# Mixture-of-experts up projections that contract 128 + 64 rows, and filler matmuls placed anew

## What was changed

The second layer norm of m1 and m3 (numbers 3 and 7) cuts the 192 channels into 128 and 64. The 64 are written twice side by side, so that the second transpose puts them on partitions 0 to 63 and again on 64 to 127. An up matmul over 128 rows goes to the full array; the remaining 64 rows of `w1` lie on partitions 0 to 63 and those of `w2` on 64 to 127 of one weight tile, and their matmuls alternate between the two halves of the array's rows, each into its own PSUM bank. The weights take 3 instead of 4 columns' worth of space a partition, on 128 partitions instead of 96; their bytes are the same. The slots of m1 become smaller, and with them the counts of finished experts on which the loads of the soft mixture's weights wait. The router contracts 128 + 64 too. The table of fillers changes at the Haar transform, at several layer norms and in the attentions a1 and a3.

```diff
 WARM = {
-    "start": 8, "tokenizer": (3, 3, 3, 2, 3, 1),
-    "norm": (14, 7, 7, 7, 9, 7, 9, 7), "turned": (1, 1, 2, 2, 2, 2, 2, 2),
+    "start": 8, "haar": 6, "tokenizer": (3, 3, 3, 2, 3, 1),
+    "norm": (19, 7, 7, 8, 11, 7, 9, 8), "turned": (1, 1, 2, 3, 2, 2, 2, 2),
     "rwkv": 20,
-    "copies": {"a1": 3, "a2": 3, "a3": 5}, "scores": {"a1": 0, "a2": 0, "a3": 1}, "softmax": {"a1": 2, "a2": 4, "a3": 5},
+    "copies": {"a1": 3, "a2": 3, "a3": 5}, "scores": {"a1": (0, 0, 0, 0), "a2": (0, 0, 0, 0), "a3": (0, 3, 0, 1)}, "softmax": {"a1": 4, "a2": 4, "a3": 5},
...
                 pe.matmul(ps[:, 2 + m2, 0:3 * NC], haar, folds[:, m2, :, :], start=True, stop=True)\
                     .then_inc(S["haar_mm"], 1)
+            stay_warm(pe, WARM["haar"], 4)
...
             for half in range(2):
-                cols = slice(half * DH, half * DH + DH)
-                v.tensor_scalar(xn[:, cols], h[:, cols], mv[:, 0:1], rstd[:, :], ALU.subtract, ALU.mult)\
-                    .then_inc(S["ln_xn"], 1)
+                if n not in PACKED:
+                    cols = slice(half * DH, half * DH + DH)
+                    out, x = xn[:, cols], h[:, cols]
+                elif half == 0:
+                    out, x = xn[:, 0:128], h[:, 0:128]
+                else:
+                    out = xn[:, 128:256].rearrange("p (a n) -> p a n", a=2)
+                    x = h[:, 128:D].unsqueeze(1).to_broadcast([128, 2, 64])
+                v.tensor_scalar(out, x, mv[:, 0:1], rstd[:, :], ALU.subtract, ALU.mult).then_inc(S["ln_xn"], 1)
...
+        PACKED = (3, 7)
...
-                size = 4 * rows_ * nc_ + nc_ * D
+                size = 3 * rows_ * nc_ + nc_ * D
...
+                x = tok(xm[:, 0, :])[:, :, 0:T]
                 for w in range(2):
                     for m4 in range(nc_):
-                        for k in range(2):
-                            m = pe.matmul(ps[0:rows_, 2 * (e % 2) + w, NT * m4:NT * m4 + NT],
-                                          up[:, w, k, rows_ * m4:rows_ * m4 + rows_], tok(xt[:, k, :])[:, :, 0:T],
-                                          start=k == 0, stop=k == 1)
-                    m.then_inc(c.sems["hid_mm"], 1)
+                        pe.matmul(ps[0:rows_, 2 * (e % 2) + w, NT * m4:NT * m4 + NT],
+                                  up[:, w, rows_ * m4:rows_ * m4 + rows_], x, start=m4 == 0, stop=False)
+                for m4 in range(nc_):
+                    for w in range(2):
+                        at = slice(64 * w, 64 * w + 64)
+                        m = pe.matmul(ps[0:rows_, 2 * (e % 2) + w, NT * m4:NT * m4 + NT],
+                                      up[at, 2, rows_ * m4:rows_ * m4 + rows_], tok(xm[at, 1, :])[:, :, 0:T],
+                                      start=False, stop=m4 == nc_ - 1)
+                        if m4 == nc_ - 1:
+                            m.then_inc(c.sems["hid_mm"], 1)
```

More of the change, by code:

```diff
@@ L57 @@
 SPLIT_W = 4992
-M1_W = 2816
-BIG_W = 8 * M1_W
+M1_W = 2304
+BIG_W = 20480
 WARM = {
-    "start": 8, "tokenizer": (3, 3, 3, 2, 3, 1),
-    "norm": (14, 7, 7, 7, 9, 7, 9, 7), "turned": (1, 1, 2, 2, 2, 2, 2, 2),
+    "start": 8, "haar": 6, "tokenizer": (3, 3, 3, 2, 3, 1),
+    "norm": (19, 7, 7, 8, 11, 7, 9, 8), "turned": (1, 1, 2, 3, 2, 2, 2, 2),
     "rwkv": 20,
-    "copies": {"a1": 3, "a2": 3, "a3": 5}, "scores": {"a1": 0, "a2": 0, "a3": 1}, "softmax": {"a1": 2, "a2": 4, "a3": 5},
+    "copies": {"a1": 3, "a2": 3, "a3": 5}, "scores": {"a1": (0, 0, 0, 0), "a2": (0, 0, 0, 0), "a3": (0, 3, 0, 1)}, "softmax": {"a1": 4, "a2": 4, "a3": 5},
     "turn": {"a2": 3, "a3": 3}, "weigh": {"a1": 0, "a2": 0, "a3": 2},
@@ L115, in vit_tower @@
         h = sb("h", 128, D)
-        xn = sb("xn", 128, D)
+        xn = sb("xn", 128, 256)
         XT = NX + 4
@@ L127, in vit_tower @@
         inb = sb("inb", 128, 6)
-        wrouter = sb("wrouter", DH, 2, 17)
+        wrouter = sb("wrouter", 128, 2, 17)
         cmask = sb("cmask", 128, T)
@@ L140, in vit_tower @@
         xt = xt_store[0:DH, :, 1:1 + NX]
+        xm = sb("xm", 128, 2, NX)
         xt97 = xt_store[:, :, 1:1 + NX]
@@ L465, in tokenizer_dve @@
             v.wait_ge(S["ln_stat"], 1)
-            link(v.scalar_tensor_tensor(xn[:, :], h[:, :], mv[:, 0:1], ln_scale[:, :], ALU.subtract, ALU.mult))
+            link(v.scalar_tensor_tensor(xn[:, 0:D], h[:, :], mv[:, 0:1], ln_scale[:, :], ALU.subtract, ALU.mult))
             v.wait_ge(S["ln_std"], 1)
             link(v.reciprocal(rstd[:, :], std[:, :]))
-            link(v.scalar_tensor_tensor(h[:, :], xn[:, :], rstd[:, :], ln_shift[:, :], ALU.mult, ALU.add))
+            link(v.scalar_tensor_tensor(h[:, :], xn[:, 0:D], rstd[:, :], ln_shift[:, :], ALU.mult, ALU.add))
         def statistics_dve(v, x):
@@ L502, in normalize_act @@
                 act.wait_ge(S["ln_tp"], 2 * n + 1)
-                act.activation(xt[:, 0, :], ps[0:DH, 6, 0:NX], ACT.Copy).then_inc(S["ln_xt"], 1)
+                if n in PACKED:
+                    act.activation(xm[:, 0, :], ps[:, 6, 0:NX], ACT.Copy).then_inc(S["ln_xt"], 1)
+                else:
+                    act.activation(xt[:, 0, :], ps[0:DH, 6, 0:NX], ACT.Copy).then_inc(S["ln_xt"], 1)
                 load_table(act, then)
@@ L511, in layernorm_dve @@
             v.wait_ge(S["ln_tp"], 2 * n + 2)
-            v.tensor_copy(xt[:, 1, :], ps[0:DH, 7, 0:NX]).then_inc(S["ln_xt"], 1)
+            if n in PACKED:
+                v.tensor_copy(xm[:, 1, :], ps[:, 7, 0:NX]).then_inc(S["ln_xt"], 1)
+            else:
+                v.tensor_copy(xt[:, 1, :], ps[0:DH, 7, 0:NX]).then_inc(S["ln_xt"], 1)
             xt_ready(v, n)
@@ L518, in layernorm_pe @@
                 pe.wait_ge(S["ln_xn"], 2 * n + 1 + half)
-                pe.transpose(ps[0:DH, 6 + half, 0:NX], xn[:, half * DH:half * DH + DH], ident[:, :])\
-                    .then_inc(S["ln_tp"], 1)
+                if n not in PACKED:
+                    m = pe.transpose(ps[0:DH, 6 + half, 0:NX], xn[:, half * DH:half * DH + DH], ident[:, :])
+                else:
+                    m = pe.transpose(ps[:, 6 + half, 0:NX], xn[:, 128 * half:128 * half + 128], ident[:, :])
+                m.then_inc(S["ln_tp"], 1)
             if n < 2:
@@ L761, in attn_pe @@
                 m.then_inc(c.sems["s_mm"], 1)
-                stay_warm(pe, WARM["scores"][c.tag], 3)
+                stay_warm(pe, WARM["scores"][c.tag][g], 3)
             for par in range(2):
@@ L1034, in __init__ @@
                 self.n, self.tag, self.col0, self.nr = n, tag, col0, nr
-                size = 4 * rows_ * nc_ + nc_ * D
-                self.routed = [(rows_, nc_, cut(big_w, base + size * e, 2, 2, rows_ * nc_, rows=DH),
-                                cut(big_w, base + size * e + 4 * rows_ * nc_, nc_, D, rows=rows_), e) for e in range(8)]
+                size = 3 * rows_ * nc_ + nc_ * D
+                self.routed = [(rows_, nc_, cut(big_w, base + size * e, 3, rows_ * nc_),
+                                cut(big_w, base + size * e + 3 * rows_ * nc_, nc_, D, rows=rows_), e) for e in range(8)]
                 self.experts = self.routed
                 if shared:
-                    up = cut(attn_w, SHARED_W, 2, 2, 768, rows=DH)
-                    down = cut(attn_w, SHARED_W + 4 * 768, 6, D)
-                    self.experts = [(128, 3, up[:, :, :, 384 * i:384 * i + 384], down[:, 3 * i:3 * i + 3, :], 8)
+                    up = cut(attn_w, SHARED_W, 3, 768)
+                    down = cut(attn_w, SHARED_W + 3 * 768, 6, D)
+                    self.experts = [(128, 3, up[:, :, 384 * i:384 * i + 384], down[:, 3 * i:3 * i + 3, :], 8)
                                     for i in range(2)] + self.routed
@@ L1057, in vit_tower @@
         SHARED_W = 2304
-        A3_END = SHARED_W + 4 * 768 + 6 * D
+        A3_END = SHARED_W + 3 * 768 + 6 * D
         assert A3_END <= ATTN_W
@@ L1067, in moe_pe @@
             for k in range(2):
-                m = pe.matmul(ps[:, 6, 0:c.nr], xt[:, k, :], wrouter[:, k, c.col0:c.col0 + c.nr], start=k == 0, stop=k == 1)
+                at = slice(0, 128 >> k)
+                m = pe.matmul(ps[:, 6, 0:c.nr], xm[at, k, :], wrouter[at, k, c.col0:c.col0 + c.nr], start=k == 0, stop=k == 1)
             m.then_inc(c.sems["r_mm"], 1)
@@ L1601, in _ @@
             attention_weights(att3)
-            up, down = cut(attn_w, SHARED_W, 2, 2, 768, rows=DH), cut(attn_w, SHARED_W + 4 * 768, 6, D)
+            up, down = cut(attn_w, SHARED_W, 3, 768), cut(attn_w, SHARED_W + 3 * 768, 6, D)
             sp.dma_start(up, a["m3_shared_up"]).then_inc(moe3.loaded[0], 16)
@@ L1760, in lay_out @@
     o["inb"] = sq["L0_ffn_in_bias"].reshape(6, 128).T
-    o["wrouter"] = weights(np.concatenate([sq["L1_ffn_router_w"], sq["L3_ffn_router_w"], sq["L3_ffn_sg_w"]], 1), DH)
+    router = np.concatenate([sq["L1_ffn_router_w"], sq["L3_ffn_router_w"], sq["L3_ffn_sg_w"]], 1)
+    o["wrouter"] = np.stack([router[:128], np.concatenate([router[128:], np.zeros_like(router[128:])])], 1)
```

(2 more changed lines are left out.)

## What the kernel has to compute

```python
x = layernorm(h)                              # 192 channels a token
p = softmax(x @ router_w + router_b)          # 8 experts; m3: top 2, m1: top 1
# m1: 8 experts, 192 -> 512 -> 192
# m3: 8 routed experts, 192 -> 192 -> 192, and a shared one, 192 -> 768 -> 192, with a sigmoid gate
y_e = (silu(x @ w1[e]) * (x @ w2[e])) @ w3[e]
h = h + sum_e gate_e * y_e
```

## Where the time went without the edit

| | before |
|---|---|
| time, median of 3 runs | 263.5 us (262.53 to 264.04) |
| the profiled execution: time, span of its slowest core | 264.3 us, 262.4 us (core 7) |
| spans of the other seven cores | 251.5 to 255.1 us |
| mean granted clock, core 7, the others | 0.952, 0.976 to 0.992 |
| PE, weight loads (PEld), DVE, ACT busy on core 7 | 92%, 74%, 47%, 38% of the span |
| chain that ended last: PE, DVE, ACT, DMA | 71%, 17%, 4%, 3% |
| up projections (L1080), down projections (L1094) in that chain | 19%, 7% |

### Profiler output for the unedited kernel

How to read it: one execution, slowest core, us unless ns; L and a number is a source line. 1 busy time by engine, 2 the same in 40 slices (tenths; PEclk the granted TensorE clock), 3 DMA queues, 4 the chain that set the end, 5 groups by cost and what they waited for, 6 DMA issues and landing times.

```text
span 262.4 us, 4608 instructions; the slowest of 8 cores (251.5 to 262.4 us)
## 1 busy us (share of the span) xinstructions
PE 241.4 (92%) x1849; PEld 193.4 (74%) x1849; DVE 122.8 (47%) x339; ACT 99.3 (38%) x195; POOL 57.1 (22%) x76
## 2 busy tenths in 40 slices
PE   7899969799788999999989999799999899999994
PEld 3877547478576999999958656587868557759994
DVE  3848748621965311212243437978262352444632
ACT  4532335263375400010331655695173312464112
POOL 6996942000003000086000001651000010000000
PEclk9999979999979658999999999999999999799998
DMA  6999999999700924679279249100000000000000
GB/s 156 245 254 245 245 237 235 237 242 243 197 0 2 273 88 111 191 194 265 87 192 275 78 115 248 44 2 0 2 0 1 1 0 2 2 0 0 2 0 12
DMA packets 9189, 31.01 MB, mean 118 GB/s; under 512 B 1760, under 2 KB 3084, under 8 KB 8208
## 3 DMA queue, kind: packets, MB, share of 16 engines
q1 hardware_dynamic: 9024, 30.13, 45.2%
q10 hardware_dynamic: 144, 0.59, 0.9%
HBM read 30.64 MB, written 0.08 MB: 117 GB/s over the span
## 4 chain that ended last, share of the span: by engine, by line
PE 71%; DVE 17%; ACT 4%; DMA 3%; issue 3%; SPq 1%; DVEq 0%; ACTq 0%
PE ps L1080 19%; PE ps L1094 7%; PE ps L741 5%; PE ps L182 5%; PE ps L1303 4%; PE ps L1323 3%; DMA early<-in_pl_w 3%; PE ps L541 2%; PE ps L1292 2%; DVE xn L494 2%; DVE early L400 2%; PE ps L1293 2%; PE ps L766 2%; PE ps L519 2%; PE ps L777 1%
## 5 line engine op out<-in xcount | busy, mean ns | idle before, releaser
L182 PE MATMUL ps<-idle 128*128 128x512 bf16 x173 | 47.0, 399 | 1.3 <-POOL idle L1613 1.3
L1080 PE MATMUL ps<-xt_store,big_w 96*128 96x102 f32 (+1 forms) x384 | 47.9, 288 | 0.0
L1080 PEld LDWEIGHTS ps<-xt_store,big_w 96*128 96x128 f32 (+1 forms) x384 | 47.6, 203 | 0.0
L182 PEld LDWEIGHTS ps<-idle 128*128 128x128 bf16 x173 | 17.6, 104 | 16.1 <-issue 2.9
L177 ACT ACT_TABLE_LOAD x21 | 26.9, 1283 | 1.1 <-PEq L1827 0.7
L1107 ACT ACTIVATE early<-ps 128x408 f32<-128x408 f32 (+2 forms) x18 | 7.6, 422 | 51.2 <-PE ps L1080 51.1
L1166 DVE TENSOR_TENSOR ht<-early,ps 128x408 f32<-128x408 f32 (+2 forms) x18 | 8.5, 471 | 37.0 <-PE ps L1080 37.0
L1383 POOL CAST soft_w_high<-big_w 97x1536 fp32r<-97x1536 f32 x4 | 5.9, 1463 | 71.7 <-PE ps L1281 45.1
L1094 PE MATMUL ps<-big_w,ht 128*128 128x192 f32 (+1 forms) x96 | 19.1, 340 | 0.0
L1094 PEld LDWEIGHTS ps<-big_w,ht 128*128 128x128 f32 (+1 forms) x96 | 16.1, 199 | 0.1
L382 POOL TENSOR_SCALAR early<-ident,vec 96x96 f32<-96x96 f32 x27 | 14.3, 544 | 1.8 <-DMA ident<-in_ident 1.8
(11 more groups left out here) (244 smaller groups left out, 415.0 us busy)
## 6 DMA issues: line engine op xcount, KB each, us to landing
big_w<-in_m_up SPq DMA_DIRECT2D x8, 768.0 KB, 30.6
big_w<-in_soft_w SPq DMA_DIRECT2D x8, 576.0 KB
big_w<-in_m_down SPq DMA_DIRECT2D x8, 384.0 KB, 30.3
big_w<-in_m_up SPq DMA_DIRECT2D x8, 288.0 KB, 6.1
attn_w<-in_a_k SPq DMA_DIRECT2D x2, 576.0 KB, 12.2
big_w<-in_m_down SPq DMA_DIRECT2D x8, 144.0 KB, 7.6
attn_w<-in_m_shared_up SPq DMA_DIRECT2D x1, 1152.0 KB, 9.2
rows<-in_rows SPq DMA_DIRECT2D x1, 872.5 KB
```

The lines of the kernel that those rows point to most:

```text
L182: pe.matmul(ps[:, bank, :], idle[:, 0:128], idle, start=True, stop=True)
L1080: m = pe.matmul(ps[0:rows_, 2 * (e % 2) + w, NT * m4:NT * m4 + NT], up[:, w, k, rows_ * m4:rows_ * m4 + rows_], tok(xt[:, k, :])[:, :, 0:T ...
```

## Expected

The prediction took both mixtures of experts to be bound by TensorE. From 263.5 us it took 8 for the up projections, added 0.5 for fillers and took 3.5 for the clock: 252.5 us, range 246.5 to 259.

## On the chip

Change in run time: -5.2%.

The kernel takes 250.81 us, the median of four executions, against 263.77 us before. Three of the four lie between 249.55 and 251.01 us; in the fourth, of 279.61 us, the four cores of one die had mean granted clocks of 0.81 to 0.90, and without it the ratio is 0.9482, with a 95% interval of 0.9424 to 0.9539. The profiled execution took 250.61 us, and its slowest core, core 7, has a span of 248.8 us where core 7 before had 262.4. The other cores lie between 246.9 and 248.4 us.

The account below looks back on a forecast made before the run.

Parts of the forecast that it names:

- TensorE bounds both mixtures, so what its up projections save is saved in the end: Up projections of m1 and m3: they follow one another without a wait, so the 11.3 us saved is all on the path.
- Two 64-row matmuls on different row halves cost as much as one: Up projections of both mixtures: alternating 64-row pairs overlap and count as one, so a quarter of each up projection goes.
- Going from the full to the divided array and back costs 0.2 us: Twice an expert the array changes between full and divided: 0.2 us a round trip, 3.4 us over 17 groups.
- a saving of 11.3: Up projections of both mixtures: a quarter of each goes, 8 x 0.89 + 1.36 + 8 x 0.35 = 11.3 us.
- 8 had been forecast: Net gain of the up projections, about 8 us: 11.3 us saved against 3.4 us for changes of array division.
- The fillers cost 0.5 us where they do not hide in waits: New fillers: they fall mostly into waits for VectorE and ScalarE, and 0.5 us is charged for them.
- More filler makes the fall of the clock rarer, but some core of the eight will often still fall, so half of its worth is credited, 3.5 us: Fillers ahead of m1: a low clock there becomes rarer, but the slowest of eight cores counts; about 3.5 us credited.
- Divided-array phases could lower the clock and make it slower: Strongest way to slower: one core runs a whole mixture at half speed, ending near 268 us; chance of slower 0.05.

## Review

### Why the prediction was right in its total and wrong in two of its terms

The main cause of the 13 us is the granted clock at the start of the first mixture of experts, and what keeps it up is two filler matmuls in the layer norm ahead of it. On the slowest core before, the low clock there cost 6.5 of the 13.6 us by which this core got shorter, and a second fall, in the last attention, about 1.5 us. With just these two fillers taken out, the changed kernel took 258.49 instead of 250.81 us, and six of its eight cores had a granted clock of 0.50 to 0.59 from 86 to 96 us, early in that mixture. With the changed up projections and these two as the only new fillers it took 253.87 us, against 258.26 us with no new filler. The second cause, 4.5 us, is the up projections themselves. The forecast of 252.5 us came out near the time by luck: a gain that it put too high and one that it put too low made up for each other.

- *TensorE bounds both mixtures, so what its up projections save is saved in the end.* Right. On a core whose clock was full in both kernels, the first mixture went from 39.11 to 34.89 us.
- *Two 64-row matmuls on different row halves cost as much as one.* Right. A pair took 0.225 us, a full-array matmul 0.222. The Trainium skill (TensorEngine Tiling (Array Packing), Key Properties) says that different tiles load weights and multiply in parallel. The cost of a pair agrees, though which of the two overlaps was not separated. With the pairs' order changed to all of one half first, the 64-row phase of an expert of the first mixture rose from 1.07 to 1.60 us.
- *Going from the full to the divided array and back costs 0.2 us.* This term was mis-sized: 0.35 us, measured by doubling the round trips, which lengthened an expert of the first mixture from 4.33 to 4.68 us and a routed one of the second from 2.07 to 2.42. There are 18 groups and not 17, as the shared expert comes in two, so that is 6.3 us instead of 3.4 against a saving of 11.3. The router contracts 64 rows in its second matmul now, so the first expert of each mixture also comes behind a divided phase (1.96 us for its 128-row matmuls instead of 1.76), which makes 0.4 us more. The sum is then 4.6 us, and 4.5 were measured where 8 had been forecast. The routed experts of the second mixture gain nothing at all: 2.07 us before and after. The 0.2 us had been worked out by comparing time per record of two attentions with different shapes. The changed kernel lets such a cost be read more directly, though of a finer division of the array (16 rows by 64 columns): 24 score records in one go take 0.65 us where 12 between fillers took 0.48, so 12 cost 0.17 and 0.31 us are fixed. The Trainium skill (TensorEngine Tiling (Array Packing), Key Properties) also says that a change of tiling mode drains TensorE. A fixed cost at each change fits that, with 0.17 us inside the divided phase and 0.18 to 0.20 us in what follows.
- *The fillers cost 0.5 us where they do not hide in waits.* No such cost shows: the eight cores reach the first up matmul of the first mixture after 84.5 us on average, where before it was 85.4 us.
- *More filler makes the fall of the clock rarer, but some core of the eight will often still fall, so half of its worth is credited, 3.5 us.* The mechanism was right, the size was not. With the old up projections the new fillers alone brought 263.77 us to 255.37, 8.4 us; with the new up projections they brought 258.26 to 250.81, 7.5 us. The fall was no rare accident of one core: in ten executions of the kernel before, of 262.78 to 266.43 us, two to five cores show the span and the mean clock of a core that fell, and one that took 255.53 us has none. With the two fillers the fall was not just rarer: none of the 40 cores of five profiled executions had it. What the fillers win at layer norm 0 and in the attentions, some 3 us (253.87 against 250.81 us), was not in the forecast, which counted the fall ahead of the first mixture alone.
- *Divided-array phases could lower the clock and make it slower.* Did not happen: in the changed kernel every core has a clock of 1.00 from 86 to 99 us. Nor does the contraction over 128 rows raise it: with the old fillers the clock fell as before, and the up projections of the first two experts and a down projection took 13.36 instead of 7.56 us.

### What to carry to other kernels

Before a long stretch of TensorE work, look at the granted clock of every core in its first microseconds, not only at the average: here a fall just behind idle gaps of 0.3 and 0.6 us cost most of the cores that had it about 6 us, and the slowest of eight cores sets the time. Two fillers of 0.2 us each were worth 4.4 us while the other fillers stayed as before, and 7.7 us together with the new ones. A fall that hits some cores in some executions takes many cores and executions to judge: one profile of the kernel before shows one core of eight, other executions two to five.

Splitting a contraction into 128 + 64 rows pays when the halves run in pairs and a group is long: one round trip to the divided array cost as much as 1.6 full matmuls of an expert with four pairs a group, which gained 0.54 us, and as much as two of one with two pairs a group, which gained nothing. Measure such a fixed cost by doubling how often it occurs, or from two group sizes of one shape, not from times per record of different shapes.

### What the runs showed of the hardware that was not expected

Once at half speed, TensorE mostly stayed there for about 13 us although it was busy without a gap: core 7 of the kernel before had a mean clock of 0.53 from 86.1 to 99.1 us with 13.00 us of PE busy, and without the two fillers five cores showed 0.50 over 10.00 us of busy time; a granted clock of 0.50 is the lower of the two levels, 1.2 GHz. The Trainium skill (TensorE: Matmul & The Clock Gate, Part 1) says that sustained busy time brings back 2.4 GHz. In these rows a float32 stretch that the profile counts as fully busy did not do so for 13 us. One core came back sooner: with the changed up projections and the fillers of before, core 1 was at half clock only from about 84.5 to 87.9 us. Why the clock comes back when it does is open.

Two matmuls on different row halves overlap even when they are not neighbours in the program: with two of each half in a row the phase took 0.53 us, as when alternating (0.52), and with four of each in a row 1.60 us, where alternation took 1.07 and no overlap would be about 1.96, an estimate: the 1.07 us and four more matmuls of 0.222 us.
